# Moving four output products out of and into the last recurrence of a fused sequence kernel, and splitting its last store

## The chip, the cores and the metric

One core of one Trainium2 chip runs the whole program. The metric is the device time of one execution in microseconds. Lower is better.

## The reference

The input x is 4 batches of 512 rows of 256 numbers. It goes through four layers: a gated state-space block with cross attention, a cross attention with a feed-forward part, a cross attention with a gelu, and a third part of the output that matters here. After its own cross attention this last layer (called L3 below) runs a recurrence over the 512 rows with a state of 64 numbers for each batch and multiplies every state by a 64x256 matrix:

```python
U = (xn @ W_in.T + b_in) @ Bmat
def step(s, u_t):
    s = jax.nn.silu(s @ A.T) + u_t
    return (s, s)
_, states = jax.lax.scan(step, zeros, U.transpose(1, 0, 2))
ssm_out = jnp.einsum('tbs,sh->bth', states, Cmat)
x = residual + ssm_out
mod = program_probs.mean(axis=1) @ W_prog.T + b_prog
return x + mod[:, None, :]
```

The steps of the recurrence can't be made side by side, since each needs the state of the one before. The four batches go through a step together.

## The kernel before

The 512 rows are cut into four chunks c of 128 rows (P = 128), with NB = 4 batches each, so there are 16 row blocks i = 4c + b. The attention work of all layers is laid out as quads. Each engine runs its own list of instructions, written out by hand: between the parts of a quad there are numbered points, and the tables STEPS and SCAN say at which point each step of a chain (projection, transpose, norm) or of the recurrence is issued. The recurrence of chunks 0 to 2 runs between the attention work of the chunk behind it. That of chunk 3 has nothing left to run beside. Its 128 steps are the lone steps: the last loop of TensorE (line 2049), with one Silu on ScalarE for each (line 1045). A step multiplies the old state (64x4) by four 32-column pieces of A's transpose into PSUM, ScalarE takes the Silu of it, and the next step waits for that.

Each row block also needs an output product of states by Cmat (128 states by 256 columns), added to its row of RES by VectorE (line 1528) and stored by SyncE (line 542). These products are put in three places:

- EARLY_OUT gives those issued at points at the end of the attention work, after the last quad, through early_outs (line 1920, 256 columns in one go). The last chain there is that of batch 3 in L3: transpose (tp), projection (q, line 1559), ScalarE's evacuation (line 951), product with Bmat (u_u, line 1882), ScalarE's copy into UT (line 958), and last_preload(1) (line 1907), behind which the lone steps begin. In the table of STEPS, batch 3 has tp=18, q=19, u_u=23, which are the points 12, 13 and 17 of EARLY_OUT.
- LATE_AT gives halves (128 of the 256 columns) put behind a lone step, through late_out (line 1939). Blocks 8 to 11, that is chunk 2, go there in eight halves, behind steps 6, 14, ... 62.
- FULL_AT gives halves of the first 96 rows of chunk 3 behind steps 99 to 120, through full_out (line 1928).

The last 32 rows of all four batches (ENDS = 32) are gathered in one tile of 128 partitions called ends, and get one product (line 2062), one add on VectorE (line 1542) and one store (line 547). VectorE takes the blocks in order and in pairs (it waits for the product of block i | 1), and SyncE stores them in order.

The bank of each product (early_out, line 449):

```python
at = (ps[:, 2, :], ps[:, 3, :], ps[:, 0, :], ps[:, 1, :], psT, psX[0])[i // 2]
return at[:, i % 2 * D:i % 2 * D + D]
```

Blocks 8 and 9 go to psT, the bank of the attention's values, that ScalarE empties last at line 998 (semaphore u_cv).

Of the kernel before, what the change touches and what calls it, by code (L numbers as in the profile page):

```python
# [17 lines left out]
NB = 4  # L18
T = 512
D = 256  # L20
KD = D // P
NCH = T // P
NT = NB * NCH
# [51 lines left out]
NQ = len(QUADS)  # L75
# [9 lines left out]
def last_quad(G):  # L85
    return FIRST_QUAD[G] + LAYERS[STAGES[G][1]].quads - 1
# [8 lines left out]
POINTS = dict(PE=6, ACT=7, DVE=6, POOL=2)  # L95
# [167 lines left out]
    return {name[2:]: at for name, at in step.items() if name.startswith("n_")}  # L263


EARLY_OUT = {POINTS["PE"] * NQ + at: outs for at, outs in {0: (0,), 1: (1,), 5: (2,), 8: (3, 4, 5), 15: (6,), 17: (7,)}.items()}
PRELOAD_AT = POINTS["PE"] * NQ + 12
ENDS = P // NB
LATE_AT = {6 + 8 * n: (8 + n // 2, n % 2) for n in range(8)}
FULL_AT = {P - ENDS + 3 + 3 * n: (n // 2, n % 2) for n in range(8)}  # L270
SILU_AT = POINTS["ACT"] * NQ + 9

# [18 lines left out]
def build(nc, x, ctx_in, probs, maskf, pack, kd, vd, out):  # L291
    with ExitStack() as stack:
# [5 lines left out]
        def sem(name):  # L298

            if name not in sems:  # L300
                sems[name] = stack.enter_context(nc.semaphore(name))
            return sems[name]
# [146 lines left out]
        def early_out(i):  # L449

            at = (ps[:, 2, :], ps[:, 3, :], ps[:, 0, :], ps[:, 1, :], psT, psX[0])[i // 2]
            return at[:, i % 2 * D:i % 2 * D + D]
# [6 lines left out]
        ends, last_SS = nrm[0], nrm[1][:, 0:P]  # L459
# [27 lines left out]
        @block.sync  # L487
        def _(sp):
            def load_ctx(b):
                sp.dma_start(CX[:, b * NCH:(b + 1) * NCH, :], ctx_in[b].rearrange("(k p) d -> p k d", p=P)  # L490
                             ).then_inc(sem(f"cin{b}"), 16)

            def load_x(b):
                sp.dma_start(res_by_b[:, :, b, :], x[b].rearrange("(k p) d -> p k d", p=P)).then_inc(sem(f"xin{b}"), 16)

            def load_weights(i, name):
                sp.dma_start(W[:, CUTS[i]:CUTS[i + 1]], pack[:, CUTS[i]:CUTS[i + 1]]).then_inc(sem(name), 16)

            load_weights(0, "par_c")
            load_ctx(0)  # L500
            load_weights(1, "par_k")
            load_x(0)
            load_weights(2, "par_v")
            load_weights(3, "par1")
            load_ctx(1)
            load_x(1)
            sp.dma_start(pb, probs.rearrange("b (k p) s -> p b k s", p=P)).then_inc(sem("side_in"), 16)
            for b in range(2, NB):
                load_ctx(b)
                load_x(b)  # L510

            for k in range(NT):
                b, kt = divmod(k, NCH)
                sp.wait_ge(sem("c_dve"), k + 1)
                sp.dma_start(kd[b, :, :, kt * P:(kt + 1) * P], KS[k % 2]).then_inc(sem(f"c_st{k % 2}"), 16)
                sp.dma_start(vd[b, :, kt, :], VS[k % 2]).then_inc(sem(f"c_st{k % 2}"), 16)
                if k == 3:
                    sp.wait_ge(sem("mod_dve"), 6)
                    for i in range(3):
                        for g in range(4):  # L520
                            sp.dma_start(m_rows[32 * g + i:32 * g + i + 1, :], m_part[0:1, i, :]).then_inc(sem("mask_rows"), 16)
            for s in range(2):
                sp.wait_ge(sem(f"c_st{s}"), 32 * NT // 2)
            load_weights(4, "par_late")

            sp.wait_ge(sem("m_x1"), NT - 1)
            for G, (c, li, b) in enumerate(STAGES):
                l = LAYERS[li]
                if G >= 4:
                    sp.wait_ge(sem("u_pv"), last_quad(G - 4) + 1)  # L530
                sp.dma_start(Ks[G % 4][:, 0:l.groups, :], kd[b, :, l.kgroup:l.kgroup + l.groups, :]
                             ).then_inc(sem(f"k_in{G % 4}"), 16)
                sp.dma_start(Vs[G % 4][:, :, 0:l.width], vd[b, :, :, l.vcol:l.vcol + l.width]
                             ).then_inc(sem(f"v_in{G % 4}"), 16)

            sp.wait_ge(sem("u_out"), NCH * NB)
            for b in range(NB):
                sp.dma_start(ends[b * ENDS:(b + 1) * ENDS, :], RES[P - ENDS:, (NCH - 1) * NB + b, :]).then_inc(sem("side_in"), 16)
            for i in range((NCH - 1) * NB):
                sp.wait_ge(sem("o_row"), i + 1)  # L540
                c, b = divmod(i, NB)
                sp.dma_start(out[b, c * P:(c + 1) * P, :], RES[:, i, :]).then_inc(sem("o_out"), 16)
            for b in range(NB):
                sp.wait_ge(sem("o_row"), (NCH - 1) * NB + b + 1)
                sp.dma_start(out[b, T - P:T - ENDS, :], RES[0:P - ENDS, (NCH - 1) * NB + b, :]).then_inc(sem("o_out"), 16)
            sp.wait_ge(sem("o_row"), NCH * NB + 1)
            sp.dma_start(out[:, T - ENDS:, :].rearrange("b t d -> (b t) d") if NB == 1 else out[:, T - ENDS:, :], ends).then_inc(sem("o_out"), 16)
            sp.wait_ge(sem("o_out"), 16 * (NT + 1))

        @block.gpsimd  # L550
        def _(pool):
# [125 lines left out]
        def _(act):  # L677
# [365 lines left out]
            for j in range(P):  # L1043
                act.wait_ge(sem("e_z"), j + 1)
                nc.scalar.activation(R2[0:S3, j + 1, :], psR[0:S3, NB * j:NB * (j + 1)], ACT.Silu).then_inc(sem("e_r"), 1)  # L1045

        @block.vector
        def _(dve):
# [496 lines left out]
        def _(pe):  # L1545
# [193 lines left out]
            for k in range(NT):  # L1739
                r, X = rooms[k % 2], bank[k % 2]  # L1740
                c, b = divmod(min(k, NT - 1), NB)
# [168 lines left out]
            def early_outs(f):  # L1910
                if f == PRELOAD_AT:
                    last_preload(0)
                for i in EARLY_OUT.get(f, ()):
                    c, b = divmod(i, NB)
                    pe.wait_ge(sem("r_ss"), c + 1)
                    if i == 0:
                        pe.wait_ge(sem("u_exp"), 4 * NQ)
                    if i == 4:
                        pe.wait_ge(sem("u_ev_dve"), 2 * NQ)
                    mm(early_out(i), SS[:, c * P:(c + 1) * P, b], cm[:, :], start=True, stop=True).then_inc(sem("o_mm"), 1)  # L1920

            def full_out(b, half):
# [10 lines left out]
            def late_out(i, half):  # L1933

                c, b = divmod(i, NB)
                if half == 0:
                    pe.wait_ge(sem("r_ss"), c + 1)
                    pe.wait_ge(sem("u_cv" if i < 10 else "u_out"), NQ if i < 10 else NB * NCH)
                ins = mm(early_out(i)[:, half * P:(half + 1) * P], SS[:, c * P:(c + 1) * P, b], cm[:, half * P:(half + 1) * P],
                         start=True, stop=True)  # L1940
                if half:
                    ins.then_inc(sem("o_mm"), 1)
# [106 lines left out]
            for j in range(P):  # L2049
# [5 lines left out]
                ins.then_inc(sem("e_z"), 1)  # L2055
                if j in LATE_AT:
                    late_out(*LATE_AT[j])
                if j in FULL_AT:
# [91 lines left out]
```

## Time and profile before

| | |
|---|---|
| median of three runs | 1422.5 us |
| the three runs | 1422.37, 1422.5 and 1666.83 us |
| the profiled execution | 1422.29 us |
| its span in the trace | 1420.5 us |
| what lies around the span | 1.79 us |
| TensorE busy | 1315.6 us (93%) |
| VectorE, ScalarE busy | 1046.8 us (74%), 1032.1 us (73%) |
| mean granted clock of TensorE | 0.972 |

Times below are microseconds from the start of the span. PE is TensorE's matmuls and PEld its weight loads, DVE is VectorE, ACT is ScalarE, SPq is SyncE's queue of transfers, L2053 is line 2053 of the kernel before. Clock 1.00 is 2.4 GHz and 0.50 is 1.2 GHz.

### The profile page before, as it was taken

Reading aid. Unit: us, or ns where it says so; the run is one execution under the profiler, and the core shown is the slowest. Engines: PE = TensorE matmul, PEld = TensorE weight load, DVE = VectorE, ACT = ScalarE, POOL = GpSimd, SP = SyncE. Lnnn points to the kernel's source line nnn. Section 1 sums busy time; section 2 is a strip of 40 time slices with the busy share of each in tenths; the row PEclk is TensorE's granted clock in tenths of the full one; section 3 lists DMA queues with packets and bytes.
Section 4 is the critical chain, followed back from the end, with each engine's and each line's share of the span. In section 5 each row is a group of like instructions: output and inputs, shape, how many; then the busy total and the mean of one; then the engine's idle time right before and its main releaser. Section 6 shows DMA issues by size and latency. Waiting matters only on the chain.

```text
span 1420.5 us, 36834 instructions
## 1 busy us (share of the span) xinstructions
PE 1315.6 (93%) x13716; PEld 975.5 (69%) x13716; DVE 1046.8 (74%) x2346; ACT 1032.1 (73%) x3174; POOL 244.7 (17%) x369
## 2 busy tenths in 40 slices
PE   7999999998999889999999999998999999999855
PEld 6788766665676566777766777776677777667643
DVE  4766777776787888778888877888887788888400
ACT  4566687767787778777877877787787778777522
POOL 2000121110001450000145100005320000533000
PEclk9999999999999999999999999999999999999855
DMA  9232230004221112212111221210121121110100
GB/s 316 79 105 84 73 118 2 1 3 146 59 81 44 61 52 70 60 62 90 32 35 58 90 58 37 88 61 31 61 75 62 47 90 43 50 42 21 35 16 15
DMA packets 70085, 90.62 MB, mean 64 GB/s; under 512 B 5588, under 2 KB 59092, under 8 KB 69524
## 3 DMA queue, kind: packets, MB, share of 16 engines
q1 hardware_dynamic: 69796, 88.00, 19.2%
q8 instruction: 110, 1.80, 0.5%
q14 instruction: 67, 0.55, 0.1%
q0 software_dynamic: 112, 0.26, 0.1%
HBM read 71.33 MB, written 16.78 MB: 62 GB/s over the span
## 4 chain that ended last, share of the span: by engine, by line
PE 77%; DVE 10%; ACT 7%; issue 5%; POOL 1%; DMA 0%; DVEq 0%; ACTq 0%; SPq 0%; POOLq 0%
PE ps L1552 20%; PE ps L1975 12%; PE ps L2004 9%; PE ps L1559 9%; PE ps L1566 8%; PE ps L1958 3%; DVE arena L1486 3%; PE ps L2053 3%; ACT arena L982 2%; PE ps L1634 2%; PE ps L1790 2%; PE ps L1771 2%; ACT arena L975 2%; DVE nmax L1469 1%; ACT R L1045 1%
## 5 line engine op out<-in xcount | busy, mean ns | idle before, releaser
L975 ACT ACTIVATE arena<-ps,nmax 128x512 f32<-128x512 f32 x640 | 436.9, 689 | 5.4 <-DVE nmax L1469 2.7
L1552 PE MATMUL ps<-W,arena 128*128 128x128 f32 x2896 | 424.4, 280 | 7.7 <-ACT arena L975 4.7
L1552 PEld LDWEIGHTS ps<-W,arena 128*128 128x128 f32 x2896 | 325.0, 145 | 101.1 <-issue 66.7
L982 ACT COPY arena<-ps 128x512 f32<-128x512 f32 x320 | 187.6, 586 | 127.0 <-PE ps L1552 124.4
L1463 DVE TENSOR_REDUCE nmax<-ps 128x1 f32<-128x512 f32 x320 | 212.3, 684 | 89.4 <-PE ps L1975 64.7
L1486 DVE COPY arena<-ps 128x512 f32<-128x512 f32 x320 | 211.7, 686 | 29.2 <-PE ps L1552 20.5
L2004 PE MATMUL ps<-arena 128*32 128x128 f32 x5120 | 173.3, 276 | 32.6 <-ACT arena L982 31.9
L1975 PE MATMUL ps<-W,arena 32*128 32x512 f32 x1280 | 182.5, 637 | 15.0 <-DVE arena L1486 11.8
L1469 DVE TENSOR_REDUCE nmax<-ps 128x2 f32<-128x1024 f32 x160 | 193.8, 1211 | 0.3
L563 POOL TENSOR_TENSOR st<-st,W 128x1 f32<-128x1 f32 x80 | 44.5, 556 | 795.2 <-DVE st L1074 787.5
L2004 PEld LDWEIGHTS ps<-arena 128*32 128x32 f32 x5120 | 130.4, 109 | 61.0 <-ACT arena L982 57.0
L1958 PEld LDWEIGHTS ps<-R,at 128*128 128x128 f32 x570 | 85.6, 189 | 80.0 <-DVE R L1448 53.8
L975 ACT ACTIVATION_READ_ACCUMULATOR arena<-ps,nmax 128x1 f32 x640 | 131.0, 205 | 0.0
L967 ACT ACTIVATE th<-ps 64x4 f32<-64x4 f32 x384 | 63.8, 166 | 69.4 <-PE ps L1958 64.1
L1559 PE MATMUL ps<-arena,W 128*128 128x128 f32 x704 | 96.2, 279 | 0.9 <-ACT arena L784 0.7
L1958 PE MATMUL ps<-R,at 128*128 128x4 f32 x570 | 95.7, 238 | 1.2 <-DVE R L1448 0.8
L1448 DVE SCALAR_TENSOR_TENSOR R<-th,ps 64x4 f32<-64x4 f32 x384 | 55.8, 145 | 54.7 <-ACT th L967 51.0
L1566 PE MATMUL ps<-W,arena 128*128 128x256 f32 x352 | 91.3, 382 | 1.3 <-ACT arena L879 0.7
L1559 PEld LDWEIGHTS ps<-arena,W 128*128 128x128 f32 x704 | 85.8, 191 | 3.9 <-ACT arena L898 1.4
L1975 PEld LDWEIGHTS ps<-W,arena 32*128 32x128 f32 x1280 | 52.7, 183 | 35.9 <-issue 21.3
L652 POOL TENSOR_SCALAR W<-W 128x256 f32<-128x256 f32 x80 | 68.3, 853 | 7.0
L1566 PEld LDWEIGHTS ps<-W,arena 128*128 128x128 f32 x352 | 60.6, 190 | 9.8 <-issue 3.3
(258 smaller groups left out, 1745.1 us busy)
## 6 DMA issues: line engine op xcount, KB each, us to landing
W<-keys SPq DMA_DIRECT2D x48, 512.0 KB, 3.6
arena<-values SPq DMA_DIRECT2D x48, 512.0 KB, 5.1
keys<-W SPq DMA_DIRECT2D x16, 448.0 KB, 3.0
values<-W SPq DMA_DIRECT2D x16, 448.0 KB, 3.6
W<-keys SPq DMA_DIRECT2D x16, 256.0 KB, 2.8
arena<-values SPq DMA_DIRECT2D x16, 256.0 KB, 3.3
W<-in_pack SPq DMA_DIRECT2D x1, 3180.0 KB, 10.0
CX<-in_ctx SPq DMA_DIRECT2D x4, 512.0 KB, 11.3
```

The source lines that it names most:

```text
L652: nc.gpsimd.tensor_scalar(r, r, a, None, ALU.add).then_inc(sem("L2_bent"), 1)
L975: nc.scalar.activation(Pr[:, a, :], ps[:, a, :], ACT.Exp, bias=nmax[:, u % 32:u % 32 + 1], accum_out=den[:, u % 32:u % 32 + 1]).then_inc(s ...
L982: nc.scalar.copy(PT[:, (4 * Q + a) % 8, :, :].rearrange("p k n -> p (k n)"), psT).then_inc(sem("u_ev_act"), 1)
L1463: nc.vector.tensor_reduce(nmax[:, u % 32:u % 32 + 1], ps[:, a, :], AX, ALU.max, negate=True).then_inc(sem("u_mx"), 1)
L1469: nc.vector.tensor_reduce(nmax[:, u % 32:u % 32 + 2], ps[:, 2:4, :], AX, ALU.max, negate=True).then_inc(sem("u_mx"), 1)
L1486: nc.vector.tensor_copy(PT[:, (4 * Q + a) % 8, :, :].rearrange("p k n -> p (k n)"), ps[:, a, :]).then_inc(sem("u_ev_dve"), 1)
L1552: ins = nc.tensor.transpose(dst[:, k * P:(k + 1) * P], src[:, k * P:(k + 1) * P], ident)
L1559: ins = mm(dst[:, g * P:(g + 1) * P], w(wname, KD)[:, kk, g * P:(g + 1) * P], src[:, kk, :], start=kk == 0, stop=kk == KD - 1)
L1566: ins = mm(dst, src[:, kk, :], w(wname, parts)[:, kk, at_col:at_col + n], start=kk == 0, stop=kk == parts - 1)
L1958: mm(psR[:, NB * j:NB * (j + 1)], at2[:, :], R2[:, j, :], start=False, stop=True, skip_group_check=True).then_inc(sem("r_z"), 1)
L1975: ins = mm(ps[:, g, :], qT[b][rows, q, :], Ks[G % 4][rows, l.key_group(q), :], start=True, stop=l is not L0)
L2004: ins = mm(psT[32 * g:32 * g + 32, 0:P], Vs[G % 4][:, kt, first:first + 32], PT[:, (4 * Q + g) % 8, kt, :], start=kt == 0, stop=kt == NCH - 1)
```

## The change

Two more products (blocks 8 and 9) go to early_outs, at the point of batch 3's product with Bmat. The product of block 7 moves from that point to the one before (15). What is left for LATE_AT is blocks 10 and 11, as four halves behind the lone steps 0, 1, 2 and 3. early_outs has a new wait for block 8, and late_out loses a choice of waits. The one store of the last 32 rows becomes four stores of 32 rows each, two issued by SyncE and two by ScalarE, which waits for VectorE's last add first. SyncE's last wait counts 20 stores in place of 17.

```diff
-EARLY_OUT = {... {0: (0,), 1: (1,), 5: (2,), 8: (3, 4, 5), 15: (6,), 17: (7,)}.items()}
+EARLY_OUT = {... {0: (0,), 1: (1,), 5: (2,), 8: (3, 4, 5), 15: (6, 7), 17: (8, 9)}.items()}
-LATE_AT = {6 + 8 * n: (8 + n // 2, n % 2) for n in range(8)}
+LATE_AT = {n: (10 + n // 2, n % 2) for n in range(4)}
@@ SyncE
             sp.wait_ge(sem("o_row"), NCH * NB + 1)
-            sp.dma_start(out[:, T - ENDS:, :]..., ends).then_inc(sem("o_out"), 16)
-            sp.wait_ge(sem("o_out"), 16 * (NT + 1))
+            for b in range(2):
+                sp.dma_start(out[b, T - ENDS:, :], ends[b * ENDS:(b + 1) * ENDS, :]).then_inc(sem("o_out"), 16)
+            sp.wait_ge(sem("o_out"), 16 * (NT + NB))
@@ ScalarE, behind the lone steps
+            act.wait_ge(sem("o_row"), NCH * NB + 1)
+            for b in range(2, NB):
+                act.dma_start(out[b, T - ENDS:, :], ends[b * ENDS:(b + 1) * ENDS, :]).then_inc(sem("o_out"), 16)
@@ TensorE, early_outs
+                    if i == 8:
+                        pe.wait_ge(sem("u_cv"), NQ)
@@ TensorE, late_out
-                    pe.wait_ge(sem("u_cv" if i < 10 else "u_out"), NQ if i < 10 else NB * NCH)
+                    pe.wait_ge(sem("u_out"), NB * NCH)
```

## Rows read from the trace of the kernel before

**Rows 1.** The page: clock by slice of 1/40 span, chain that ended last.
```profile
PEclk9999999999999999999999999999999999999855
PE 77%; DVE 10%; ACT 7%; issue 5%; POOL 1%; DMA 0%; DVEq 0%; ACTq 0%; SPq 0%; POOLq 0%
```

**Rows 2.** Timeline, lone steps: start us, duration us, engine, line, operation, count [idle before].
```profile
1341.40 0.23 PE L2053 MATMUL ps<-R,W 64*32 64x4 f32 x4 [0.27 <-ACT R L1045]
1341.90 0.23 PE L2053 MATMUL ps<-R,W 64*32 64x4 f32 x4 [0.27 <-ACT R L1045]
1342.39 0.27 PE L2053 MATMUL ps<-R,W 64*32 64x4 f32 x4 [0.27 <-ACT R L1045]
1342.60 0.83 PE L1939 MATMUL ps<-cm,SS 68*128 68x128 f32 x2
1343.36 0.27 PE L2053 MATMUL ps<-R,W 64*32 64x4 f32 x4
1343.90 0.27 PE L2053 MATMUL ps<-R,W 64*32 64x4 f32 x4 [0.27 <-ACT R L1045]
```

**Rows 3.** Windows: stretch, its length, busy us of PE, PEld, DVE, ACT, POOL, then clock, DMA share, GB/s.
```profile
1339.30:1341.80 2.50, 1.21 (x21) 0.70 (x20) 0.35 (x2) 0.79 (x5) 0.00 (x0) 1.00 0.17 46
1341.80:1342.30 0.50, 0.23 (x4) 0.14 (x4) 0.00 (x0) 0.17 (x2) 0.00 (x0) 0.86 0.31 98
1342.30:1345.00 2.70, 1.80 (x20) 1.31 (x20) 0.00 (x0) 0.71 (x5) 0.00 (x0) 0.50 0.82 274
1345.00:1414.00 69.00, 41.86 (x501) 29.06 (x502) 3.73 (x9) 19.59 (x117) 0.00 (x0) 0.50 0.06 19
```

**Rows 4.** Groups of instructions in 1339.3 to 1414.4: the late halves.
```profile
L1939 PE MATMUL ps<-cm,SS 68*128 68x128 f32 x16 | 6.7, 519 | 0.0
```

**Rows 5.** Timeline: a lone pair of 128 columns while the clock is 1.00.
```profile
1333.96 0.44 PE L1552 MATMUL ps<-W,arena 128*128 128x128 f32 x2
```

**Rows 6.** Chain that ended last, up to the lone steps: start us, us, what.
```profile
1331.94 1.51 PE ps L1920 x6
...
1337.03 0.37 ACT arena L951
1337.40 0.04 issue
1337.44 0.65 PE ps L1882 x4
1338.09 0.77 PE ps L1920 x2
1338.86 0.57 PE ps L1907 x2
```

**Rows 7.** Timeline: block 6's product, ScalarE's copy into UT, and the last copy out of psT.
```profile
1327.98 0.27 ACT L998 COPY arena<-ps 128x128 f32<-128x128 f32 x1 [1.20 <-PE ps L2004]
...
1336.56 0.74 PE L1920 MATMUL ps<-cm,SS 68*128 68x256 f32 x2
...
1338.13 0.39 ACT L958 COPY UT<-ps 64x128 f32<-64x128 f32 x1 [0.74 <-PE ps L1882]
```

**Rows 8.** Timeline: the last instructions of the program.
```profile
1416.25 0.42 DVE L1542 TENSOR_TENSOR arena<-arena,ps 128x256 f32<-128x256 f32 x1 [1.44 <-PE ps L2062]
1416.70 0.70 SPq L547 DMA_DIRECT2D out<-arena  x1
```

**Rows 9.** Waits of SyncE's queue in 1411 to 1421: total us, times, longest us.
```profile
SPq L292 <- DMA out<-arena: 2.7, 1, 2.7
```

**Rows 10.** Windows, columns as in rows 3: a store of 96 KB, and the last store.
```profile
1411.80:1412.00 0.20, 0.20 (x4) 0.14 (x4) 0.00 (x0) 0.00 (x0) 0.00 (x0) 0.50 0.00 0
1412.20:1412.40 0.20, 0.10 (x4) 0.10 (x4) 0.00 (x0) 0.05 (x1) 0.00 (x0) 0.50 0.91 266
1412.40:1412.60 0.20, 0.17 (x4) 0.08 (x4) 0.00 (x0) 0.00 (x0) 0.00 (x0) 0.50 0.22 67
...
1417.40:1418.00 0.60, 0.00 (x0) 0.00 (x0) 0.00 (x0) 0.00 (x0) 0.00 (x0) 0.50 0.01 2
...
1419.00:1419.50 0.50, 0.00 (x0) 0.00 (x0) 0.00 (x0) 0.00 (x0) 0.00 (x0) 0.50 0.26 92
1419.50:1420.00 0.50, 0.00 (x0) 0.00 (x0) 0.00 (x0) 0.00 (x0) 0.00 (x0) 0.50 0.13 43
```

**Rows 11.** Issues by line: duration ns min/median/max, first and last start.
```profile
L545 SPq DMA_DIRECT2D out<-RES x4: 316/317/346, 1399.4 to 1411.2; - x4
L538 SPq DMA_DIRECT2D arena<-RES x4: 590/591/594, 1338.5 to 1340.4; - x4
```

**Rows 12.** Transfers by tile: KB each, us from issue to landing.
```profile
arena<-RES SPq DMA_DIRECT2D x4, 32.0 KB, 1.8
arena<-in_mask POOLq DMA_DIRECT2D x1, 2.0 KB, 6.5
```

More of the change, by code:

```diff
@@ L263, in ahead @@
     return {name[2:]: at for name, at in step.items() if name.startswith("n_")}
-EARLY_OUT = {POINTS["PE"] * NQ + at: outs for at, outs in {0: (0,), 1: (1,), 5: (2,), 8: (3, 4, 5), 15: (6,), 17: (7,)}.items()}
+EARLY_OUT = {POINTS["PE"] * NQ + at: outs for at, outs in {0: (0,), 1: (1,), 5: (2,), 8: (3, 4, 5), 15: (6, 7), 17: (8, 9)}.items()}
 PRELOAD_AT = POINTS["PE"] * NQ + 12
 ENDS = P // NB
-LATE_AT = {6 + 8 * n: (8 + n // 2, n % 2) for n in range(8)}
+LATE_AT = {n: (10 + n // 2, n % 2) for n in range(4)}
 FULL_AT = {P - ENDS + 3 + 3 * n: (n // 2, n % 2) for n in range(8)}
@@ L546, in _ @@
             sp.wait_ge(sem("o_row"), NCH * NB + 1)
-            sp.dma_start(out[:, T - ENDS:, :].rearrange("b t d -> (b t) d") if NB == 1 else out[:, T - ENDS:, :], ends).then_inc(sem("o_out"), 16)
-            sp.wait_ge(sem("o_out"), 16 * (NT + 1))
+            for b in range(2):
+                sp.dma_start(out[b, T - ENDS:, :], ends[b * ENDS:(b + 1) * ENDS, :]).then_inc(sem("o_out"), 16)
+            sp.wait_ge(sem("o_out"), 16 * (NT + NB))
         @block.gpsimd
```

## The prediction

> **What bounds the kernel now.** I read the page first. The chain that ended last is 77% TensorE and no DMA, and the granted clock is high in all slices but the last three [rows 1]. The diff touches only what is issued from 1336 us on, so I went to the timeline there. From 1339.4 to 1414.4 TensorE and ScalarE take turns: four small matmuls, a Silu, four matmuls again. One such step takes 0.49 us at the full clock and 0.54 at the half (1341.40, 1341.90 and 1342.39 against 1343.36 and 1343.90) [rows 2]. In each, TensorE stands still for 0.27 us while ScalarE works. The clock falls at about 1342.2, that is 2.8 us into the lone steps, and stays at 0.50, 1.2 GHz [rows 3]. So two things set the end: the number and cost of things put between the lone steps, and what lies before and behind them. Nothing there has slack beyond those 0.27 us for each step.
>
> The profiled execution took 1422.29 us, 0.2 less than the median of 1422.5. The terms below are differences and go on either. 2% (28 us) is about what a measurement of this kernel can tell from no change, and no term here comes near it.
>
> **Term 1, eight halves leave the lone steps.** The step with a late half runs from 1342.39 to 1343.36, 0.97 us, where its neighbour takes 0.54 [rows 2]. A half costs 0.43. There are eight (16 instructions, 519 ns each) [rows 4], all of them at the half clock: -3.44 us.
>
> **Term 2, four halves come back behind steps 0 to 3.** Before, no half stands at the full clock, so this is bounded. A pair of 128-column matmuls takes 0.83 us at the half clock [rows 2], and one like it, although with 128 rows of weights against 68, 0.44 at the full clock [rows 5]. Taking the 0.39 of difference off the 0.97 leaves 0.58 for the step, 0.09 over 0.49. The ends are 0, if it fits into the wait for ScalarE, and 0.43, if the clock has fallen by then. I take 0.10 each, since these are the first 2.4 us of the lone steps and the clock held for 2.8 with less work: +0.40. The clock may then fall one step earlier or some steps later; each step is worth 0.05, which I leave at nothing.
>
> **Term 3, two more products in the last chain.** At the full clock three products in a row take 1.51 us, 0.50 each [rows 6]. Block 7 moves to the point before. There TensorE ends block 6 at 1337.30 (1336.56 + 0.74) [rows 7] and begins line 1882 at 1337.44, once ScalarE is done with line 951 at 1337.40 [rows 6]. Of the 0.50 of block 7, 0.14 are covered by this wait and 0.36 push line 1882 back. At the next point block 7's 0.77 us covered ScalarE's copy into UT (1338.13 to 1338.52) [rows 7], and line 1907 began when the product ended, at 1338.86 [rows 6]. With blocks 8 and 9 there TensorE has 0.50 more to do and nothing else to wait for. Together 0.86: two products of 0.50 less the covered 0.14. Ends: 0.6, if the shorter tail of back-to-back products hides more, and 1.1. This is the step that costs; the same work costs 1.72 (four halves) in the lone steps at the half clock and 0.86 here.
>
> The new wait ahead of block 8 (u_cv) has all TensorE work behind it, the lone steps too, but what it waits for ended at 1328.25 (1327.98 + 0.27) [rows 7], ten us before. It costs nothing; without that cover all of the end would move with it. The wait that late_out loses was long satisfied as well. VectorE's adds of blocks 6 to 11 and SyncE's stores of them all come earlier, into the first steps of the lone loop. They are off the path: stores ran at a DMA share of 0.82 from 1342.3 to 1345 [rows 3] and the step at 1343.36 still took 0.54 [rows 2]. Nobody waits for those stores before the end. SyncE's gather of the last 32 rows into ends starts 0.4 to 0.9 later, and is wanted only at 1416.25.
>
> **Term 4, the last store.** Now: VectorE ends at 1416.67, SyncE issues from 1416.70 to 1417.40 [rows 8], and its wait for the landing takes 2.7 [rows 9], up to about 1420.1, 3.4 after the issue began. Data moves from about 1418.0 to 1419.75 (the last window holds a quarter of a microsecond at the rate of the one before it) at 92 GB/s and a share of 0.26 of the DMA engines; the 96 KB store before it ran at 266 GB/s and 0.91, within 0.45 us (1412.0 to 1412.45), and its data began 0.77 after its issue at 1411.23 [rows 10, 11]. So the last store uses about four of the 16 engines. Its destination has four batches as the outermost size. Each of the four new stores is a plain block of 32 rows. Were they like the 96-row stores, with 0.32 us of issue [rows 11] and 0.77 to the first byte, the last one begins at +0.32 if SyncE and ScalarE issue side by side, or +0.96 if one behind the other, and its data ends at about +1.4 or +2.1, against +3.05 now: 1.65 or 0.95 saved. The only 32-row transfers of the trace (SBUF to SBUF) took 0.59 to issue [rows 11] and landed 1.8 after [rows 12]. With these the last lands at +0.6 + 1.8 = 2.4 side by side, 1.0 saved, or +1.8 + 1.8 = 3.6 in turn, 0.2 lost. The trace has no transfer issued by ScalarE at all. I take the prices of the stores, as these are stores, halfway between side by side and in turn: -1.3, with ends -1.65 and +0.2. ScalarE's new wait has only its two stores behind it.
>
> The Trainium skill bears on this from two sides. Its page DMA: Bandwidth & Descriptors, section Why a DMA increments its semaphore by 16 and not by 1, says that a transfer uses the largest number of engines up to 16 that divides the slowest dimension of both sides; the share of 0.26 agrees with four. The same page under Rules for kernel authors says that two transfers to disjoint partition halves aren't worth it since they share the engines and serialize. By that rule term 4 would be nothing and the total -2.2; here the one transfer doesn't fill the engines, which is why I weigh it below the first.
>
> **Sum.** -3.44 + 0.40 + 0.86 - 1.3 = -3.5 us. On 1422.29 that is 1418.8, on the median 1419.0. I say 1418.9.
>
> **Rivals.**
> (a) The halves behind steps 0 to 3 cost what they cost later, because the clock falls with the chain's end or the small steps don't take them in: +1.3 on the sum (4 x 0.33), 1420.2. For it: the fall comes 2.8 us in, and I have the moment from one execution. Against: those 2.8 us held only small matmuls.
> (b) The split of the store brings nothing, as the four issues and landings go one behind the other with the prices of the 32-row rows: term 4 is 0 (or +0.2), total -2.2, 1420.3. That is also the result of the second rule above. Against: the share of 0.26.
> (c) The denser first steps keep the clock at 1.00. Each later step is then 0.05 shorter and each of the eight halves of line 1928 cheaper by up to 0.3, as 0.43 is against the 0.10 of term 2; over the whole loop 120 x 0.05 + 8 x 0.3 = 8 us, for half of the loop 3 to 4 us. Total -6 to -11, about 1415. Against: 120 steps are as sparse as before, and the clock fell on such steps.
> (d) Slower: ScalarE's stores are its first transfers, and a first transfer from an engine's own queue may land late. GpSimd's, the only other queue in the trace, landed 6.5 us after the issue with 2 KB [rows 12]. At that price the end comes 3.1 later than with the 3.4 of now, less 2.2 of the other terms: +0.9, 1423.4. It decides from a landing of 5.6 us after the issue on. Against: GpSimd's issue took place at the program's start beside the first loads.
> (e) The change doesn't do what it says: the order of VectorE's and SyncE's blocks, unchanged, would hold the lone steps. They don't wait for either until block 12's product, which waits for 12 added rows; these were there at 1377.4 before and will be by 1343. Nothing to give it a chance.
>
> **How the numbers follow.** Forecast 0.63, (a) 0.13, (b) 0.12, (c) 0.07, (d) 0.05. The low end of the known costs is -3.44 + 0 + 0.6 - 1.65 and some steps more at the full clock (0.3), -4.8; the high end -3.44 + 1.72 + 1.1 + 0.2 = -0.4. On 1422.3 to 1422.5 that is 1417.5 to 1422.1; I give 1417.3 to 1422.1, which leaves out (c) and (d), 0.12. All cases lie within 2%: same 0.98, with 0.01 on either side for what none of them names.
>
> **What would show it.** In the changed kernel's timeline: line 1882 of batch 3 starts some 0.36 later than ScalarE allows, and the first lone step 0.86 later than 1339.4; four steps of 0.58 to 0.60 and then none longer than 0.54 up to step 99; the loop of lone steps some 3.0 shorter than 75.0; the DMA share at the last stores well above 0.26, and from VectorE's last add to the end of the span 2.5 in place of 3.8. I would be wrong if steps 0 to 3 take 0.9, if the clock holds on through the loop, or if the two last engines' issues take more than 0.6 each.

## The result and the profile after

Over 15 runs of each kernel the median went from 1422.39 to 1419.89 us. The ratio is 0.9982, with an interval of 0.9974 to 0.9989, so the change gives 1.6 to 3.7 us. The forecast was 1418.9, which is 3.5 us less than before. Two executions of the kernel before (1666.83 and 2479.75 us) and one of the changed kernel (2478.76) were slow ones, and the ratio goes by the fast ones alone. The prediction put at 2% what a measurement can tell; the interval here is under 0.1% on either side. The profiled execution took 1419.58 us (1422.29 before), with a span of 1417.7 (1420.5 before) at a mean clock of 0.973.

The page of the changed kernel first: the clock by slice, the new queue (ScalarE's) and the chain that ended last, as in [rows 1].

```profile
PEclk9999999999999999999999999999999999999955
q10 hardware_dynamic: 96, 0.07, 0.0%
PE 76%; DVE 10%; ACT 7%; issue 5%; DMA 1%; POOL 1%; SPq 0%; DVEq 0%; ACTq 0%
```

Nothing moved in kind: TensorE still holds the end, and the clock is low in the last two slices. The answer lies in the last 85 us. The line numbers have shifted: 1559 is now 1563, 1882 is 1886, 1920 is 1926, 1907 is 1911, 2053 is 2059, 1939 is 1945, 1542 is 1546, 2062 is 2068. This is the timeline of the changed kernel from the last chain to lone step 5 (start, duration, engine, line, operation, count), answering to [rows 2, 6, 7].

```profile
1335.11 1.16 PE L1563 MATMUL ps<-arena,W 128*128 128x128 f32 x8
...
1336.10 1.20 PE L1926 MATMUL ps<-cm,SS 68*128 68x256 f32 x4
...
1337.24 0.65 PE L1886 MATMUL ps<-arena,W 128*64 128x128 f32 x4
...
1337.82 1.31 PE L1926 MATMUL ps<-cm,SS 68*128 68x256 f32 x4
1337.92 0.39 ACT L959 COPY UT<-ps 64x128 f32<-64x128 f32 x1 [1.00 <-PE ps L1886]
...
1339.63 0.23 PE L2059 MATMUL ps<-R,W 64*32 64x4 f32 x4
1339.78 0.54 PEld L1945 LDWEIGHTS ps<-cm,SS 68*128 68x128 f32 x2
1339.79 0.73 PE L1945 MATMUL ps<-cm,SS 68*128 68x128 f32 x2
...
1340.45 0.23 PE L2059 MATMUL ps<-R,W 64*32 64x4 f32 x4
...
1341.27 0.27 PE L2059 MATMUL ps<-R,W 64*32 64x4 f32 x4
1341.47 0.54 PEld L1945 LDWEIGHTS ps<-cm,SS 68*128 68x128 f32 x2
...
1342.24 0.27 PE L2059 MATMUL ps<-R,W 64*32 64x4 f32 x4
...
1343.21 0.27 PE L2059 MATMUL ps<-R,W 64*32 64x4 f32 x4
...
1343.75 0.27 PE L2059 MATMUL ps<-R,W 64*32 64x4 f32 x4 [0.27 <-ACT R L1046]
```

Two things are to be seen. The two blocks ahead of line 1886 and the two behind it lie in one run of TensorE, and ScalarE's copy into UT is done at 1338.31, long before TensorE is free for it. And the lone steps 0 to 3 take 0.82, 0.82, 0.97 and 0.97 us, where the forecast had 0.58 to 0.60. Step 4 takes 0.54 as before.

The windows of the changed kernel (length, busy us of PE, PEld, DVE, ACT, POOL, then clock, DMA share, GB/s) tell when the clock fell and how the last stores ran; they answer to [rows 3, 10].

```profile
1339.60:1340.20 0.60, 0.60 (x7) 0.56 (x6) 0.31 (x1) 0.17 (x1) 0.00 (x0) 1.00 0.19 50
1341.00:1341.30 0.30, 0.30 (x4) 0.18 (x4) 0.00 (x0) 0.00 (x0) 0.00 (x0) 0.90 0.10 27
1341.30:1343.00 1.70, 1.70 (x13) 1.42 (x12) 0.00 (x0) 0.33 (x2) 0.00 (x0) 0.50 0.56 183
1345.00:1412.00 67.00, 37.44 (x496) 25.46 (x494) 2.22 (x5) 19.88 (x119) 0.00 (x0) 0.50 0.06 19
1416.00:1416.40 0.40, 0.00 (x0) 0.00 (x0) 0.00 (x0) 0.00 (x0) 0.00 (x0) 0.50 0.62 164
1416.40:1416.80 0.40, 0.00 (x0) 0.00 (x0) 0.00 (x0) 0.00 (x0) 0.00 (x0) 0.50 0.56 151
```

A mean clock of 0.90 over 0.30 us is 0.24 at 1.00 and 0.06 at 0.50, so the clock fell at about 1341.24, 1.6 us into the lone steps. In the same way [rows 3] gives 1342.16 for the kernel before, 2.8 us in. The last stores run at a DMA share of 0.62 and 0.56 in place of 0.26.

The end of the changed kernel in the timeline, answering to [rows 8]:

```profile
1414.78 0.42 DVE L1546 TENSOR_TENSOR arena<-arena,ps 128x256 f32<-128x256 f32 x1 [1.44 <-PE ps L2068]
1415.23 0.78 SPq L548 DMA_DIRECT2D out<-arena  x2
1415.23 0.86 ACTq L1049 DMA_DIRECT2D out<-arena  x2
```

ScalarE's issues in the changed kernel by source line (ns min/median/max, first and last start), as in [rows 11]:

```profile
L1049 ACTq DMA_DIRECT2D out<-arena x2: 391/413/435, 1415.2 to 1415.7; - x2
```

The last transfers of the changed kernel by tile (KB each, us from issue to landing), as in [rows 12]:

```profile
out<-arena SPq DMA_DIRECT2D x2, 32.0 KB, 1.5
out<-arena ACTq DMA_DIRECT2D x2, 32.0 KB, 1.7
```

And SyncE's last wait in the changed kernel, as in [rows 9]:

```profile
SPq L292 <- DMA out<-arena: 1.3, 1, 1.3
```

SyncE and ScalarE issue side by side, ScalarE's transfers land 1.7 us after their issue, and SyncE waits 1.3 in place of 2.7.

Set side by side, from line 1559 or 1563 to the end:

| stretch | before | after | difference | forecast |
|---|---|---|---|---|
| last chain, to the first lone step | 3.80 (1335.57 to 1339.37) | 4.52 (1335.11 to 1339.63) | +0.72 | +0.86 |
| lone steps, to the add behind them | 75.07 (1414.44) | 73.34 (1412.97) | -1.73 | -3.04 |
| to the end of VectorE's last add | 2.23 (1416.67) | 2.23 (1415.20) | 0 | 0 |
| to the end of the span | 3.83 | 2.50 | -1.33 | -1.3 |
| sum | 84.93 | 82.59 | -2.34 | -3.5 |

The span differs by 2.8, as the changed kernel came to this stretch 0.46 earlier in its profiled execution. That is spread: nine further kernels with the same code ahead of it began the stretch at 1335.26 to 1335.77. So below I compare this **tail** (from the start of line 1559 or 1563's eight matmuls in the last chain to the end of the span) beside the ratios.

The tail has a spread of its own, as the clock doesn't fall at the same moment in each profile. Two of the kernels below have the same products at the same places as the changed kernel: one with one wide store, and one with all four stores on SyncE. These are the windows of their falls, in this order (columns as in [rows 3]):

```profile
1342.60:1343.00 0.40, 0.40 (x2) 0.34 (x2) 0.00 (x0) 0.08 (x1) 0.00 (x0) 0.77 0.86 292
```

```profile
1340.80:1341.20 0.40, 0.40 (x2) 0.18 (x1) 0.00 (x0) 0.00 (x0) 0.00 (x0) 0.61 0.31 82
```

The clock fell 3.0 us into the lone steps of the first (they begin at 1339.78) and 0.6 into those of the second (1340.28), against 1.6 in the changed kernel. A half costs 0.10 more at the half clock (0.43 against 0.33) and a step 0.05, so the four steps with a half took 3.38 and 3.82 us in place of 3.58. Differences of up to some 0.2 us between two tails are thus not to be read as an effect of the edit.

### The profile page after: what moved, and what is told of

It is laid out like the page before. It is cut to its first block, busy times and chain, and to the rows that moved or that the text cites. A ratio compares the mean times of both kernels' runs of the same rounds, so it can differ in the third digit from the quotient of the medians.

```text
span 1417.7 us, 36828 instructions
## 1 busy us (share of the span) xinstructions
PE 1313.0 (93%) x13712; PEld 973.7 (69%) x13712; DVE 1046.4 (74%) x2346; ACT 1030.8 (73%) x3174; POOL 244.2 (17%) x369
## 4 chain that ended last, share of the span: by engine, by line
PE 76%; DVE 10%; ACT 7%; issue 5%; DMA 1%; POOL 1%; SPq 0%; DVEq 0%; ACTq 0%
PE ps L1556 20%; PE ps L1981 11%; PE ps L2010 9%; PE ps L1570 8%; PE ps L1563 8%; PE ps L1964 3%; DVE arena L1490 3%; PE ps L2059 3%; ACT arena L983 2%; PE ps L1638 2%; PE ps L1794 2%; PE ps L1775 2%; ACT arena L976 2%; DVE nmax L1473 2%; DVE nmax L1467 1%
```

## Experiments

Each diff is against the changed kernel unless it says otherwise. "Ratio" is against the kernel before in the same series of runs, with 9 or 10 runs of the kernel named.

### The split of the store alone

The kernel before, with the four stores (SyncE's two, ScalarE's two and the waits) and nothing else of the change:

```diff
+            for b in range(2):
+                sp.dma_start(out[b, T - ENDS:, :], ends[b * ENDS:(b + 1) * ENDS, :]).then_inc(sem("o_out"), 16)
...
+            for b in range(2, NB):
+                act.dma_start(out[b, T - ENDS:, :], ends[b * ENDS:(b + 1) * ENDS, :]).then_inc(sem("o_out"), 16)
```

> The kernel before with the four stores alone, all products where they were. Theory (the terms add up): from VectorE's last add to the end of the span 2.5 us in place of 3.83, the lone steps 75.0 us as before, time 1.3 us under before, ratio 0.9991. Rival (the split helps only because the other stores are out of the way by then): under 0.5 us, ratio above 0.9996.

Measured: 1421.02 us, ratio 0.9990 (0.9981 to 1.0000), -1.3 us, an interval that just reaches no change. The tail is 83.62, -1.31. The profile has nearly the changed kernel's end, 2.56 us from the end of VectorE's add (1416.34) to the end of the span (1418.9), against 2.50. Timeline of this kernel:

```profile
1415.92 0.42 DVE L1546 TENSOR_TENSOR arena<-arena,ps 128x256 f32<-128x256 f32 x1 [1.44 <-PE ps L2066]
1416.37 0.78 SPq L548 DMA_DIRECT2D out<-arena  x2
```

Term 4 stands, by itself, as the tail shows it.

### The products alone

The kernel before, with early_outs and late_out as changed, and the one store:

```diff
-EARLY_OUT = {... 15: (6,), 17: (7,)}.items()}
+EARLY_OUT = {... 15: (6, 7), 17: (8, 9)}.items()}
-LATE_AT = {6 + 8 * n: (8 + n // 2, n % 2) for n in range(8)}
+LATE_AT = {n: (10 + n // 2, n % 2) for n in range(4)}
```

> The changed kernel with the one store of before. Theory: the two other terms, as the changed trace shows them, +0.72 in the last chain and -1.73 in the lone loop, so 1.0 us under before, ratio 0.9993; the end behind VectorE's last add 3.8 us. As predicted blind it would have been 2.2 us under before. Rival (the gain is all in the store): no difference from before.

Measured: 1420.92 us, ratio 0.9991 (0.9982 to 1.0000), -1.4 us; the tail is 83.84, -1.09. The steps 0 to 3 are again 0.82, 0.82, 0.97 and 0.97, and SyncE's last wait is 2.7. The two tails add up: -1.31 - 1.09 = -2.40 against -2.34 for both parts together, closer than the spread of the clock would make one expect. The profiles give no sign that the parts touch each other, and what is missing lies in the products.

### Is it their place?

The four halves stand behind steps 6, 14, 22 and 30, as the kernel before has them:

```diff
-LATE_AT = {n: (10 + n // 2, n % 2) for n in range(4)}
+LATE_AT = {6 + 8 * n: (10 + n // 2, n % 2) for n in range(4)}
```

> The changed kernel with its four late halves behind steps 6, 14, 22 and 30 in place of 0 to 3. Theory (a late half costs 0.33 us at the full clock and 0.43 at the half, and the clock falls on its own): four halves at 0.43, against 0.33, 0.33, 0.43, 0.43, so 0.2 more, less up to 0.15 for three or four more steps at the full clock; within 0.3 us of the changed kernel. Rival, as predicted blind (a half at the full clock is nearly free): 1.0 to 1.3 us slower than the changed kernel.

Measured: 1419.99 us, ratio 0.9985 (0.9975 to 0.9994); tail 82.78, 0.19 over the changed kernel's. Each of the four steps is 0.97, 0.43 over its neighbours: 4 x 0.43 = 1.72 against the 1.52 of the changed kernel (below), which is this 0.2. So putting the halves first instead of later is worth 0.2 us, no more than the spread, and not the 1.3 (4 x 0.33) on which term 2 rested.

This profile shows one thing more. Its first six steps hold no half, as in the kernel before, and yet the clock fell 1.4 us into them, where the kernel before held it for 2.8:

```profile
1341.20:1341.40 0.20, 0.03 (x2) 0.03 (x2) 0.00 (x0) 0.12 (x1) 0.00 (x0) 0.55 0.16 41
```

So the earlier fall in the changed kernel can't be put down to its halves.

### Is it their weights?

The states SS are stored step by step with the four batches beside each other, so the 128 weight columns of one batch are every fourth number, 16 bytes apart. Here the late halves read 128 neighbouring columns:

```diff
-                ins = mm(early_out(i)[:, half * P:(half + 1) * P], SS[:, c * P:(c + 1) * P, b], cm[:, half * P:(half + 1) * P],
+                ins = mm(early_out(i)[:, half * P:(half + 1) * P], SSraw[0:S3 + NB, (c * NB + b) * P:(c * NB + b + 1) * P], cm[:, half * P:(half + 1) * P],
```

> The changed kernel, in which the late halves (blocks 10 and 11) load 128 neighbouring columns of the state as weights in place of every fourth column; these two blocks thus get other states and their output is not the reference's. Theory A (the load of weights with a step of 4 elements takes 0.27 us each at either clock, and so the half at the full clock does not shrink): the two loads fall from 0.54 us to 0.3 or less at the full clock, and the first steps from 0.82 to 0.60 us. Theory B (a pair of fp32 matmuls between two steps costs this whatever its weights are): 0.54 and 0.82 us stay.

One run, without an interval, and with blocks 10 and 11 computed from other states than the reference's: 1418.41 us, tail 81.33, which is 1.26 less than the changed kernel's. Timeline of this kernel, steps 0 to 2:

```profile
1339.95 0.30 PEld L1945 LDWEIGHTS ps<-cm,SS 68*128 68x128 f32 x2
1339.95 0.49 PE L1945 MATMUL ps<-cm,SS 68*128 68x128 f32 x2
...
1340.37 0.23 PE L2059 MATMUL ps<-R,W 64*32 64x4 f32 x4
...
1340.94 0.23 PE L2059 MATMUL ps<-R,W 64*32 64x4 f32 x4
```

The two loads take 0.30 instead of 0.54, and the steps 0 to 3 take 0.57 to 0.58 each, the price of the forecast. All four end before the clock falls, 2.6 us in. The edit changes where the weights lie and, with it, which numbers they are; the next kernel has the same numbers as the reference in the plain layout, and its first step takes 0.58 too. So the layout is the cause: a weight load that steps by four numbers. The changed kernel's own rows show the 0.54 at either clock (1339.78 at 1.00, 1341.47 at 0.50).

The Trainium skill's page SBUF — State Buffer, section Door 1: The DMA port swizzle, says that SBUF works in 16-byte lines and that each access that crosses to a new line pays a penalty. A step of four 4-byte numbers is a new line for every column, and the trace agrees with the penalty (0.54 against 0.30). The same passage counts a step of up to four such numbers as free; for these weight loads the trace shows that it isn't, and the measurement decides.

### The states stored batch by batch

If stepped weights cost 0.24 for each load pair, all products of the third part pay it. This kernel changes only the view of SS:

```diff
-        SS = SSraw[0:S3 + NB, :].rearrange("p (t b) -> p t b", b=NB)
+        SS = SSraw[0:S3 + NB, :].rearrange("p (b t) -> p t b", b=NB)
```

> The changed kernel with the states stored batch by batch (each batch's 512 states side by side) in place of step by step, so that every product's weights, in the chain, late and full, are neighbouring columns; the values are the same. Theory A (the spread-out load takes 0.27 us at either clock, a plain one 0.15): steps 0 and 1 fall from 0.82 to 0.58 us, steps at the half clock by 0.05 at most, three products in a row from 1.51 to 1.3; two to four such steps and seven products in the chain give 1.0 to 1.6 us under the changed kernel. Rival: VectorE's writes of the states, now spread out (line 1458, 0.69 us), or ScalarE's one-time copy get longer by as much, and nothing is gained.

Measured: 1421.85 us, ratio 0.9997 (0.9988 to 1.0007): the gain of the change is gone. The loads did get shorter and the tail too (81.69, -0.90). Step 0, at the full clock, takes 0.58, and steps 2 and 3, at 0.50, take 0.93 in place of 0.97. But the tail begins at 1339.71, 4.6 later. The rival of this run held: the cost moved to those who write SS. The loads of step 0 in the timeline of this kernel:

```profile
1344.03 0.30 PEld L1945 LDWEIGHTS ps<-cm,SS 68*128 68x128 f32 x2
```

ScalarE's one copy of SS in the timeline, first of this kernel, then of the changed kernel:

```profile
329.36 3.70 ACT L884 COPY SS<-W 4x2048 f32<-4x2048 f32 x1
```

```profile
329.39 1.89 ACT L884 COPY SS<-W 4x2048 f32<-4x2048 f32 x1
```

VectorE's three writes of SS went from 0.68 to 1.05 us as well. The copy is 1.8 longer, and the work behind it in the profile came some 3.9 later. The rest is TensorE's clock. TensorE waited 1.73 us for ScalarE, and soon after the clock fell. Timeline and window of this kernel, then the same window of the changed kernel:

```profile
333.81 0.63 PE L1556 MATMUL ps<-W,arena 128*128 128x128 f32 x4 [1.73 <-ACT arena L983]
335.00:340.00 5.00, 4.87 (x48) 4.01 (x50) 1.67 (x4) 3.28 (x11) 0.00 (x0) 0.50 0.02 5
```

```profile
335.00:340.00 5.00, 3.93 (x57) 2.40 (x55) 3.79 (x7) 3.35 (x9) 0.00 (x0) 1.00 0.00 0
```

The clock was at 0.50 from about 334.5 to 341.2, and the changed kernel has nothing like it there. Not each execution seems to pay this: three of the ten took 1423.2 at a mean clock of 0.971, the profiled one among them, and four took 1421.1 to 1421.5 at 0.973. So the 4.6 are more than the median execution lost. That the wait made the clock fall is likely from one profile, and not shown.

### No late halves at all

Blocks 10 and 11 go to the last point too, so no half is left in the lone steps:

```diff
-... 17: (8, 9)}.items()}
+... 17: (8, 9, 10, 11)}.items()}
-LATE_AT = {n: (10 + n // 2, n % 2) for n in range(4)}
+LATE_AT = {}
```

> The changed kernel with blocks 10 and 11 too at the last point of the chain, and no late halves. Theory: two more products of 0.50 in the chain against 0.33 + 0.33 + 0.43 + 0.43 in the steps: 0.5 us under the changed kernel. As predicted blind (a half at the full clock costs 0.10) it would be 0.6 us over it.

Measured: 1419.41 us, ratio 0.9978 (0.9969 to 0.9987); tail 81.99, 0.60 less than the changed kernel's. Timeline of this kernel:

```profile
1338.32 2.24 PE L1926 MATMUL ps<-cm,SS 68*128 68x256 f32 x8
...
1341.06 0.23 PE L2059 MATMUL ps<-R,W 64*32 64x4 f32 x4
```

The last chain is 0.93 longer (5.45 against 4.52), 0.47 for each block, and the lone steps are 1.6 shorter. A whole product costs less than its two halves. The counts fit: it has two loads of stepped weights (0.54), where its two halves have four. By the ratio alone this kernel isn't clear of the changed one, as the intervals overlap.

### One wide store

The gather into ends puts the rows step by step, so that the one store has 32 as its outermost size; SyncE issues it alone:

```diff
-                sp.dma_start(ends[b * ENDS:(b + 1) * ENDS, :], RES[P - ENDS:, (NCH - 1) * NB + b, :])...
+                sp.dma_start(ends[b::NB, :], RES[P - ENDS:, (NCH - 1) * NB + b, :])...
-            for b in range(2):
-                sp.dma_start(out[b, T - ENDS:, :], ends[b * ENDS:(b + 1) * ENDS, :]).then_inc(sem("o_out"), 16)
+            sp.dma_start(out[:, T - ENDS:, :].rearrange("b t d -> t b d"), ends).then_inc(sem("o_out"), 16)
```

ScalarE's stores go, and last_SS is written in the same order.

> The changed kernel with one store again, issued by SyncE, but with the rows in ends ordered step by step (four batches side by side), so that the outermost size of the store is 32 in place of 4. Theory (what cost was the number of engines, not the number of stores): the DMA share rises from 0.26 to 0.7 or more, data ends 1.4 after the issue, and from VectorE's last add to the end of the span 2.2 to 2.5 us, as with four stores or a little less. Rival (it takes separate stores or two issuing engines): 3.8 us, and the time 1.3 us over the changed kernel.

Measured: 1419.86 us, ratio 0.9983 (0.9974 to 0.9992); tail 82.44, 0.15 less than the changed kernel's. The clock's later fall gives 0.2 of it, VectorE's add ahead of the last product 0.1 (0.28 in place of 0.37), and the end itself is 0.1 longer. From the end of VectorE's last add to the end of the span it takes 2.6. The store's issue in the timeline of this kernel, and then the window in which its data moves (columns as in [rows 3]):

```profile
1415.11 0.62 SPq L547 DMA_DIRECT2D out<-arena  x1
```

```profile
1416.40:1416.80 0.40, 0.00 (x0) 0.00 (x0) 0.00 (x0) 0.00 (x0) 0.00 (x0) 0.50 0.90 302
```

The same 128 KB in one transfer run at a share of 0.90 where [rows 10] has 0.26, with nothing changed in the store but the order of its rows, and so the outermost size, 32 for 4. So what the one store lacked was engines, and neither four stores nor two issuers are needed to get them: one wide store does as well. The Trainium skill's page DMA: Bandwidth & Descriptors, section Why a DMA increments its semaphore by 16 and not by 1, has the number of engines follow from that size, and this run agrees. Its rule against two disjoint transfers (Rules for kernel authors) isn't contradicted: it speaks for one full transfer, and here the four were no better than that.

### All four stores on SyncE

```diff
-            for b in range(2):
+            for b in range(NB):
...
-            act.wait_ge(sem("o_row"), NCH * NB + 1)
-            for b in range(2, NB):
-                act.dma_start(out[b, T - ENDS:, :], ends[b * ENDS:(b + 1) * ENDS, :]).then_inc(sem("o_out"), 16)
```

> The changed kernel with all four stores of the last 32 rows issued by SyncE, none by ScalarE. Theory (the engines of the DMA were what cost, and issues of one engine go one behind the other at 0.31 to 0.42 us each): the last store is issued two issues later, +0.7 us over the changed kernel. Rival (the two engines' issues share something and go in turn anyway): no difference from the changed kernel.

Measured: 1420.95 us, ratio 0.9987 (0.9978 to 0.9997), and 3.3 us from the end of VectorE's last add to the end of the span. The issues of this kernel by source line:

```profile
L548 SPq DMA_DIRECT2D out<-arena x4: 315/421/423, 1416.1 to 1417.4; - x4
```

Two more issues of 0.42 each in a row cost 0.8 at the end; that is what ScalarE's part in the stores is worth. The tail is 83.63, 1.04 over the changed kernel's; the other 0.2 is in the steps with a half, where the clock fell early (0.92, 0.97, 0.96 and 0.97).

### Work in TensorE's gaps

One bf16 matmul of ones by ones is put into each lone step from step 4 on that has no other product, into the 0.27 us in which TensorE waits for ScalarE:

```diff
-                if j in FULL_AT:
+                elif j in FULL_AT:
                     full_out(*FULL_AT[j])
+                elif j < P - 1:
+                    for _ in range(1):
+                        mm(psX[1][:, 0:128], ones_b[:, :], ones_b[:, 0:128], start=True, stop=True)
```

> The changed kernel with one more matmul behind each lone step that has no product (bf16, 128 by 128 by 128, all ones, into a bank that nobody reads any more). Theory (the clock falls for want of work in the lone steps): the granted clock stays at 1.00 to the end, steps take 0.50, the eight halves on line 1934 less, and the time is 5 to 8 us under the changed kernel. Rival A (this is too little work for the clock): clock 0.50 as before, steps 0.54 or, if the filler doesn't fit into the wait for ScalarE, up to 0.7, thus 0 to 15 us slower. Rival B: the clock stays, but the filler delays each step by more than the 0.05 that this gives.

Measured: 1419.81 us, ratio 0.9982 (0.9973 to 0.9992); tail 82.62. TensorE is busy 50.57 of the 55 us from 1345 to 1400, the clock stays at 0.50, and the steps take 0.54. The matmul costs nothing and brings nothing, the low end of rival A.

### The best of it together

No late halves and one wide store, that is both sets of edits above, of which these are the core:

```diff
-... 17: (8, 9)}.items()}
+... 17: (8, 9, 10, 11)}.items()}
-LATE_AT = {n: (10 + n // 2, n % 2) for n in range(4)}
+LATE_AT = {}
-            for b in range(2):
-                sp.dma_start(out[b, T - ENDS:, :], ends[b * ENDS:(b + 1) * ENDS, :]).then_inc(sem("o_out"), 16)
+            sp.dma_start(out[:, T - ENDS:, :].rearrange("b t d -> t b d"), ends).then_inc(sem("o_out"), 16)
```

> The changed kernel with all of blocks 8 to 11 in the chain and one store with the step-by-step order. Theory (both shown singly): 0.5 for the products, 0.0 to 0.1 for the store, so 0.5 under the changed kernel, 1419.3.

Measured: 1419.63 us, ratio 0.9977 (0.9967 to 0.9986), -3.1 us in its series; tail 81.93, 0.66 less than the changed kernel's.

Then the same with the states stored batch by batch, and ScalarE's copy and VectorE's write made to walk SS in the order of memory:

```diff
-        SS = SSraw[0:S3 + NB, :].rearrange("p (t b) -> p t b", b=NB)
+        SS = SSraw[0:S3 + NB, :].rearrange("p (b t) -> p t b", b=NB)
-                nc.scalar.copy(SS[S3:, :, :], w("eyeb")...unsqueeze(1).to_broadcast([NB, T, NB])
+                nc.scalar.copy(SS[S3:, :, :].rearrange("p t b -> p b t"), w("eyeb")...unsqueeze(2).to_broadcast([NB, NB, T])
-                    nc.vector.scalar_tensor_tensor(SS[0:S3, c * P:(c + 1) * P, :], R2[0:S3, 1:, :], 0.5,
+                    nc.vector.scalar_tensor_tensor(SS[0:S3, c * P:(c + 1) * P, :].rearrange("p t b -> p b t"),
+                                                   R2[0:S3, 1:, :].rearrange("p t b -> p b t"), 0.5,
```

> The kernel before this one (all early, one store), and the states batch by batch, with VectorE's writes and ScalarE's one copy walking through memory in its order, so that they write side by side. Theory: ScalarE's copy is back at 1.9 us (3.7 in the first try, where everything behind came 3.9 us later), VectorE's write at 0.7, and the chain's products are back to back at 0.43 in place of 0.50 us, nine of them with the isolated ones at 0.6 in place of 0.73: 0.6 to 1.0 under the kernel without it, 1418.4. Rival: VectorE's reads with a step cost what its writes did (1.05 us), 0.35 comes back, and if ScalarE's copy stays at 3.7 it is slower by 3.

Measured: 1419.24 us, ratio 0.9975 (0.9965 to 0.9985), -3.5 us; tail 81.39, 0.54 under the one before it. Timeline of this kernel:

```profile
1328.90 1.08 DVE L1454 SCALAR_TENSOR_TENSOR SS<-R,UT 64x512 f32<-64x512 f32 x1
...
1338.55 1.99 PE L1923 MATMUL ps<-cm,SS 68*128 68x256 f32 x8
```

ScalarE's copy is back to 1.89, and the four blocks take 1.99 in place of 2.24. But VectorE's write stayed at 1.08, since now its two sources are read with a step instead, and TensorE waits for the add behind it, 1.17 us instead of 0.63. By the medians of one series this is 0.39 under the kernel without the plain weights, less than the 0.6 to 1.0 expected. Of the kernels that compute all of it, this has the lowest median, 3.5 us under the kernel before. By the ratios it is about 1 under the changed one, and 0.3 to 0.4 under the kernel with no late halves and the one before this; all these intervals overlap.

### TensorE without a gap

The last kernel, with two such matmuls behind each lone step from step 0 on, but behind the last and those with another product:

```diff
+                elif j < P - 1:
+                    for _ in range(2):
+                        mm(psX[1][:, 0:128], ones_b[:, :], ones_b[:, 0:128], start=True, stop=True)
```

> The kernel with all early, one store and plain weights, and two matmuls of ones (bf16, 128 by 128 by 128) behind each lone step without a product, from step 0 on, so that they start at the full clock. Theory (one of them from step 4 on was too little, or too late): the clock stays at 1.00, steps take 0.50, and it is 6 us under the kernel without them. Rival (fillers of this kind don't hold the clock): it falls as before, and two of them at the half clock don't fit into the 0.27 us of waiting, so each step grows by 0.1 us or more and the time by 10 us or more.

Measured: 1419.58 us, ratio 0.9978 (0.9968 to 0.9987). A window of this kernel (columns as in [rows 3]), and then a lone step in its timeline:

```profile
1345.00:1412.00 67.00, 67.00 (x718) 40.01 (x716) 2.48 (x5) 20.00 (x119) 0.00 (x0) 0.50 0.07 21
```

```profile
1343.16 0.27 PE L2056 MATMUL ps<-R,W 64*32 64x4 f32 x4
1343.36 0.13 PEld L2065 LDWEIGHTS ps<-ones_b 128*128 128x128 bf16 x2
1343.36 0.40 PE L2065 MATMUL ps<-ones_b 128*128 128x128 bf16 x2
```

Both sides missed. TensorE's records leave no gap for 67 us, and the clock still fell about 1.3 us into the lone steps (within the 0.6 to 3.4 of the other profiles) and stayed at 0.50; and the steps did not get longer than 0.54, although two extra matmuls stand in each. Whether other operands (these are all ones, and bf16) would hold the clock wasn't tried, so what would keep it in this loop stays open.

## Why the prediction was right, and where it was not

**What bounds the kernel** was read rightly: the products and the stores gave -1.09 and -1.31 in the tail, one without the other, and nothing that was called off the path (VectorE's adds, SyncE's stores, the wait for u_cv) showed up.

**Term 1 (-3.44)** stands as far as the runs show it. Sum of the lone steps: the first six took 3.02 before (1339.37 to 1342.39) and take 4.66 after (3.58 to 1343.21 and two of 0.54), +1.64; with -3.44 that makes -1.80, and -1.73 was measured.

**Term 2 (+0.40) is the step that failed: the term was mis-sized.** It measured 1.64. Of this, 1.52 are the halves (0.82 - 0.49 = 0.33 twice, 0.97 - 0.54 = 0.43 twice). The other 0.12 is the clock, which fell earlier in this profile (four of the six steps longer by 0.05), less the 0.06 by which step 0 was longer than its neighbours before (0.55). The four steps took 0.90 on average, which the prediction itself had named as a sign of being wrong. The total stayed in the range only because the range had left room for the full price of a half, 0.43. The forecast took the pair of [rows 5] as the price at the full clock, and named the number of rows as the one difference. The difference that counts was the step between the weights' columns. Two stepped loads take 0.54 at either clock; plain ones take 0.30 at the full clock, and with them the steps had just the forecast's 0.58. At the half clock, plain loads hardly help: the product of line 2068, whose weights are neighbouring columns, loads its two in 0.50, and with the states stored batch by batch a step with a half took 0.93 in place of 0.97. That is why the rows of before, with every late half at the half clock, couldn't show it. One row of the kernel before could have, and the prediction has no such row: the weight loads of an early product, in its timeline at the full clock, with the same stepped columns.

```profile
1325.88 0.54 PEld L1920 LDWEIGHTS ps<-cm,SS 68*128 68x128 f32 x2
```

A half has the same two loads. With 0.54 of loading alone, it could not have been expected to take the 0.44 of [rows 5].

**Rival (a)**, the halves cost what they cost later, came true in size (its 1.3 on the sum against 1.24), but only partly for its reason. It put it down to the clock and to small steps that don't take the halves in. The first two steps ran at the full clock and cost 0.33 each all the same, and once the weights were plain the small steps did take them in.

**Term 3 (+0.86)** measured 0.72: +0.26 up to line 1886 (2.13 against 1.87), where 0.36 was forecast, and +0.46 behind it, where 0.50 was. A block costs 0.47 when it stands in a row of four. It was right that nothing hides it.

**Term 4 (-1.3)** measured -1.33, and by itself -1.31. Its main reason, the number of engines that the outermost size lets a transfer use, is shown by the one wide store. "Side by side" was the better end of the two, as ScalarE's issues began with SyncE's, but an issue took 0.39 to 0.43 and not 0.32, which is 0.1 of the 0.3 that are missing to -1.65; where the rest went is open. So the halfway value was met by luck: its reason, issues partly in turn, was not what happened.

**The other rivals.** (b), no gain from the split: refuted; in turn on SyncE alone the stores still gain 0.5 (3.3 against 3.83). (c), the clock holds: no, it fell in the first 3.4 us of the lone steps in every profile, in the changed kernel's 1.6 us in. (d), ScalarE's first transfers land late: they landed in 1.7. (e): nothing held the lone steps.

## What to carry to other kernels

Price an operation in its new place from a row with the same access pattern of its weights, not only the same shape: the pair that looked alike was 0.24 us cheaper for each two loads. Look at the outermost size of the last store: here it ran at a DMA share of 0.26 with a size of 4 and 0.90 with 32, and reordering the rows did as much as four transfers on two queues. A plain layout for one reader is paid by the writers and other readers, so it is counted on all of them before it is changed. And before a few tenths are read out of one profile, look at where the clock fell in it.

## What the runs showed of the hardware

- A weight load of 128 columns whose fp32 elements are 16 bytes apart took 0.27 us at either clock; with neighbouring columns 0.15 at 1.00 and 0.25 at 0.50.
- ScalarE's copy of 4 x 2048 numbers took 1.89 us in memory order and 3.70 when each write went 2 KB past the last. VectorE's 64 x 512 operation took 0.68 in order, 1.05 with stepped writes and 1.08 with stepped reads.
- Transfers issued by ScalarE cost about what SyncE's do: 0.39 to 0.43 to issue and 1.7 to landing, against 0.31 to 0.42 and 1.5. Four of SyncE's in a row took 0.42 each at the median.
- The clock fell 1.4 to 3.4 us into the lone steps in six profiles whose first six steps hold no other product, and 0.6 to 3.0 us in in the five with four halves of stepped weights in the first four steps. It stayed at 0.50 with TensorE busy in all of 67 us. What sets the moment, and what would hold the clock, is open.
- After TensorE had stood still for 1.73 us and worked for 0.63, its clock was at 0.50 from 334.5 to 341.2 us, in one profile.
